# Unit 0's first layer as four unsplit fp32 matmuls, its operands in four transfers, the first norms on VectorE

**Profiler page.** One profiled execution on the slowest core, in us unless ns is written; L12 is line 12 of the kernel. 1 busy time (PEld: TensorE's weight loads), 2 busy tenths in 40 slices (PEclk: granted clock), 3 DMA queues, 4 the chain that ended last, 5 costly groups with the idle time before them and its releaser, 6 DMA issues.

```text
span 1410.2 us, 24737 instructions
## 1 busy us (share of the span) xinstructions
PE 1399.8 (99%) x6154; PEld 1156.5 (82%) x6154; DVE 1223.8 (87%) x1414; ACT 1063.0 (75%) x1546; POOL 534.8 (38%) x1014
## 2 busy tenths in 40 slices
PE   8999999999999999999999999999999999999998
PEld 6888888888888888888888888888888888888887
DVE  7898888888988888889888888888888988888885
ACT  5777777777777777777777777777777777777777
POOL 4524424334243343342433434424334244343330
PEclk9999999999999999999999999999999999999999
DMA  9999999999999999999999999999999999999996
GB/s 375 424 418 408 408 409 406 413 406 404 411 408 413 410 405 414 408 412 407 408 412 408 405 419 405 411 408 408 412 407 408 413 408 415 412 403 414 406 410 254
DMA packets 84395, 571.41 MB, mean 405 GB/s; under 512 B 9376, under 2 KB 9632, under 8 KB 19360
## 3 DMA queue, kind: packets, MB, share of 16 engines
q1 hardware_dynamic: 84384, 571.28, 99.8%
HBM read 302.81 MB, written 268.44 MB: 405 GB/s over the span
## 4 chain that ended last, share of the span: by engine, by line
PE 98%; ACT 1%; POOL 1%; DMA 0%; issue 0%; ACTq 0%; POOLq 0%
PE h_psum L352 16%; PE h_psum L350 16%; PE h_psum L351 16%; PE y_psum L412 16%; PE y_psum L410 16%; PE y_psum L411 16%; ACT y_out L461 0%; DMA lead_raw<-lead 0%; POOL rinv L215 0%; PE y_psum L388 0%; PE y_psum L392 0%; ACT h_hi L447 0%; ACT h_raw L449 0%; POOL rinv L222 0%; PE y_psum L396 0%
## 5 line engine op out<-in xcount | busy, mean ns | idle before, releaser
L461 ACT ACTIVATE y_out<-y_psum,norm_now 128x512 f32<-128x512 f32 x1024 | 713.4, 789 | 2.6 <-PE y_psum L396 2.6
L278 DVE TENSOR_TENSOR x_lo<-x_raw,x_hi 128x1024 fp32r<-128x1024 f32 x508 | 622.5, 1225 | 17.6
L447 ACT ACTIVATE h_hi<-h_psum,norm_now 128x512 fp32r<-128x512 f32 x256 | 199.7, 780 | 336.3 <-PE h_psum L352 328.0
L412 PE MATMUL y_psum<-h_hi,w_lo 128*128 128x512 f32 x1020 | 396.7, 389 | 0.0
L411 PE MATMUL y_psum<-h_lo,w_hi 128*128 128x512 f32 x1020 | 396.7, 389 | 0.0
L410 PE MATMUL y_psum<-h_hi,w_hi 128*128 128x512 f32 x1020 | 396.7, 389 | 0.0
L352 PE MATMUL h_psum<-x_hi,w_lo 128*128 128x512 f32 x1016 | 395.2, 389 | 0.0
L350 PE MATMUL h_psum<-x_hi,w_hi 128*128 128x512 f32 x1016 | 395.2, 389 | 0.0
L351 PE MATMUL h_psum<-x_lo,w_hi 128*128 128x512 f32 x1016 | 395.2, 389 | 0.0
L276 DVE CAST x_hi<-x_raw 128x1024 fp32r<-128x1024 f32 x508 | 348.8, 687 | 0.0
L225 POOL TENSOR_TENSOR norm_now<-par_now,rinv 128x5 f32<-128x5 f32 x62 | 36.8, 593 | 745.8 <-ACT y_out L461 745.8
(11 more groups left out here) (52 smaller groups left out, 401.9 us busy)
## 6 DMA issues: line engine op xcount, KB each, us to landing
x_raw<-x SPq DMA_DIRECT2D x254, 1024.0 KB, 10.1
out<-y_out SPq DMA_DIRECT2D x254, 1024.0 KB, 8.2
w_raw<-weights SPq DMA_DIRECT2D x63, 512.0 KB, 10.6
out<-y_out SPq DMA_DIRECT2D x7, 256.0 KB, 2.7
x_raw<-x SPq DMA_DIRECT2D x2, 512.0 KB, 7.4
par<-params SPq DMA_DIRECT2D x1, 775.0 KB, 15.6
lead_raw<-lead SPq DMA_DIRECT2D x1, 665.0 KB, 4.3
lead_raw<-lead SPq DMA_DIRECT2D x1, 640.0 KB, 5.5
```

The source lines that it names most:

```text
L278: dve.tensor_tensor(x_lo[:, slot, cols], x_raw[:, slot, cols], x_hi[:, slot, cols].bitcast(F32), ALU.subtract).then_inc(x_split, 1)
L412: pe.matmul(acc, wl, hh[:, cols], start=False, stop=True)\
L447: act.activation(h_hi[:, slot, :], h_psum[:, slot, :], ACT_FN.Relu, **norm(0, w_slot)).then_inc(h_done, 1)
L461: act.activation(y_out[:, slot, chunk(j)][:, cols], y_bank(j, n)[:, cols], ACT_FN.Sigmoid, **norm(1 + j, w_slot)).then_inc(y_done, 1)
```

**Timings so far.**

| | before |
|---|---|
| time, median of 3 (lowest, highest) | 1411.48 us (1411.34, 1411.52) |
| profiled execution: its time, its span | 1412.01 us, 1410.2 us |
| TensorE busy (L350 to L352, L410 to L412: 389 ns of one, overlapping) | 1399.8 us, 99% |
| VectorE busy | 1223.8 us, 87% |
| ScalarE busy | 1063.0 us, 75% |
| GpSimd busy | 534.8 us, 38% |
| DMA | 571.41 MB, mean 405 GB/s |
| VectorE, half a unit's x: high part (L276), low part (L278) | 687 ns, 1225 ns |
| VectorE, h_lo (L285) | 691 ns |
| VectorE, a channel's weights: high part (L257), low part (L259) | 687 ns, 1225 ns |
| ScalarE, h_hi (L447), h_raw (L449), one y_out (L461) | 780, 771, 789 ns |
| first transfer of `lead_raw` (665 KB), second (640 KB), issue to landing | 4.3 us, 5.5 us |

**Computes.**

```python
# x (2048, 512, 64), W1 (64, 128, 512), W2 (64, 512, 128)
h = einsum('bdc,cid->bci', x, W1) + b1
h = (h - m1) * (g1 * rsqrt(v1 + 1e-5)) + be1
h = relu(h)
y = einsum('bci,cdi->bcd', h, W2) + b2
y = (y - m2) * (g2 * rsqrt(v2 + 1e-5)) + be2
out = sigmoid(transpose(y, (0, 2, 1)))
```

**Change tried.**

- Layer 1 of unit 0 is four fp32 matmuls on the raw operands. Splits of unit 0's x are left out; its W1 is still split, for units 1 to 3.
- `lead_raw` comes in four transfers, one per chunk j, each 128 rows of 2560 B (one chunk of W1 and one of x). The parameters of channels 0 and 1 come in a transfer of their own, issued by ScalarE.
- VectorE computes the norms of channels 0 and 1, with ScalarE's Sqrt and a reciprocal and one correction step; ScalarE loads the table for Sqrt and then the one for Sigmoid.
- The warm-up matmuls read a constant, not a tile that VectorE sets.
- ScalarE makes the high part of the first half of unit 2's x, and unit 2's x comes in two transfers.
- VectorE makes h_lo of unit 1 ahead of the first half of unit 3's x (behind it before); unit 5's x is issued ahead of the rest of the parameters.

```diff
         rinv = sb("rinv", [P, W_SLOTS, GROUPS])
         fix = sb("fix", [P, W_SLOTS, GROUPS])
         norm_now = sb("norm_now", [P, W_SLOTS, 2, GROUPS])
-        warm = sb("warm", [P, P + NB], BF16)
+        dve_fix = sb("dve_fix", [P, 2, W_SLOTS, GROUPS])
+        dve_veps = sb("dve_veps", [P, W_SLOTS, GROUPS])
+        dve_root = sb("dve_root", [P, W_SLOTS, GROUPS])
+        dve_rinv = sb("dve_rinv", [P, W_SLOTS, GROUPS])
         table = sb("table", [P, 1])
 
         h_psum = ctx.enter_context(nc.psum_tensor("h_psum", [P, H_SLOTS, NB], F32))
         y_psum = ctx.enter_context(nc.psum_tensor("y_psum", [P, J, NB], F32))
         spare_psum = ctx.enter_context(nc.psum_tensor("spare_psum", [P, NB], F32))
 
-        lead_loaded = [sem(f"lead_loaded{n}") for n in range(HALVES)]
+        lead_loaded = [sem(f"lead_loaded{j}") for j in range(J)]
+        par_first = sem("par_first")
         x1_loaded = [sem(f"x1_loaded{n}") for n in range(HALVES)]
+        x2_loaded = [sem(f"x2_loaded{n}") for n in range(HALVES)]
         w0_loaded = sem("w0_loaded")
         x_loaded = [sem(f"x_loaded{s}") for s in range(X_SLOTS)]
         w_loaded = [sem(f"w_loaded{s}") for s in range(W_SLOTS)]
         out_stored = [sem(f"out_stored{s}") for s in range(X_SLOTS)]
         par_rest = sem("par_rest")
-        warm_set = sem("warm_set")
+        dve_step = sem("dve_step")
+        veps_set = sem("veps_set")
+        table_loaded = sem("table_loaded")
+        root_set = sem("root_set")
         consts_set = sem("consts_set")
         norm_step = sem("norm_step")
         norm_mid = sem("norm_mid")
...
         def half_cols(n):
             return slice(n * HC, (n + 1) * HC)
 
-        def lead_weights(n):
-
-            at = LP + n * LEAD_PART
-            return lead_raw[:, at:at + LW]
-
-        def lead_x(j):
-
-            n, m = divmod(j, J // HALVES)
-            at = LP + n * LEAD_PART + LW + m * NB
-            return lead_raw[:, at:at + NB]
+        def pair(n):
+            return slice(n * J // HALVES, (n + 1) * J // HALVES)
 
         def x_fill(g, k):
 
-            return U_BODY // X_SLOTS * g + k // X_SLOTS + (0 if k % X_SLOTS < 2 else 1)
+            return U_BODY // X_SLOTS * g + k // X_SLOTS + (0 if k % X_SLOTS < 3 else 1)
 
         def y_bank(j, n):
 
...
                         sp.wait_ge(y_done, J * (unit + 1))
                         sp.dma_start(out[unit, :, :], y_out[:, slot, :]).then_inc(out_stored[slot], DMA)
 
-            first = slice(0, LP + LEAD_PART)
-            second = slice(LP + LEAD_PART, LP + HALVES * LEAD_PART)
-            sp.dma_start(lead_raw[:, first], lead[:, first]).then_inc(lead_loaded[0], DMA)
-            sp.dma_start(lead_raw[:, second], lead[:, second]).then_inc(lead_loaded[1], DMA)
+            for j in range(J):
+                sp.dma_start(lead_raw[:, j, :], lead[j, :, :]).then_inc(lead_loaded[j], DMA)
             for n in range(HALVES):
                 sp.dma_start(x_raw[:, 1, half_cols(n)], x[1, :, half_cols(n)]).then_inc(x1_loaded[n], DMA)
             sp.dma_start(w_raw[:, 0, FW:], weights[0, :, FW:]).then_inc(w0_loaded, DMA)
-            load_x(2, 2)
+            for n in range(HALVES):
+                sp.dma_start(x_raw[:, 2, half_cols(n)], x[2, :, half_cols(n)]).then_inc(x2_loaded[n], DMA)
             load_x(3, 3)
             load_weights(1, 1)
             load_x(4, 0)
+            sp.wait_ge(first_x_split, J)
+            load_x(5, 1)
             sp.dma_start(par[:, W_SLOTS:, :, :], params[:, W_SLOTS:, :, :]).then_inc(par_rest, DMA)
-            sp.wait_ge(first_x_split, 2 * J)
-            load_x(5, 1)
             bodies(sp, body)
 
             for s in range(X_SLOTS):
...
                     step(pool.tensor_tensor(f, f, v, ALU.mult))
                     step(pool.tensor_tensor(f, f, three_halves, ALU.add))
                     step(pool.tensor_tensor(r, r, f, ALU.mult))
-                if free is not None:
-                    pool.wait_ge(y_done, free)
+                pool.wait_ge(y_done, free)
                 step(pool.tensor_tensor(scale, gamma, r, ALU.mult))
                 step(pool.tensor_tensor(f, b, mean, ALU.subtract))
                 pool.tensor_tensor(f, f, scale, ALU.mult).then_inc(norm_mid, 1)
                     return
                 for slot in range(W_SLOTS):
                     channel = CH_PER_BODY * g + W_SLOTS + slot
-                    at = FIRST_STEPS + NORM_STEPS * (channel - W_SLOTS)
+                    at = NORM_STEPS * (channel - W_SLOTS)
                     kinds = par_now[:, slot:slot + 1, :, :]
                     pool.tensor_copy(kinds, par[:, bass.ds(channel, 1), :, :]).then_inc(norm_step, 1)
                     pool.wait_ge(norm_step, at + 1)
-                    set_norm(kinds, slice(slot, slot + 1), at + 1, channel, J * Q * (channel - W_SLOTS + 1))
+                    set_norm(kinds, slice(slot, slot + 1), at + 1,
+                             channel - W_SLOTS + 1, J * Q * (channel - W_SLOTS + 1))
 
             for n, value in enumerate((EPS, -0.5, 1.5)):
                 pool.memset(consts[:, n, :, :], value).then_inc(consts_set, 1)
             pool.wait_ge(consts_set, 3)
-            pool.wait_ge(lead_loaded[0], DMA)
-            set_norm(lead_raw[:, 0:LP].rearrange("p (c k n) -> p c k n", c=W_SLOTS, k=KINDS),
-                     slice(0, W_SLOTS), 0, 1, None)
...
                 dve.tensor_tensor(w_lo[:, slot, :], w_raw[:, slot, :], w_hi[:, slot, :].bitcast(F32),
                                   ALU.subtract).then_inc(w_split, 1)
 
-            def first_weights(n, raw, cols):
-
-                dve.tensor_copy(w_hi[:, 0, cols], raw).then_inc(w0_hi, 1)
+            def first_norms():
+
+                done = [0]
+
+                def step(instruction):
+
+                    done[0] += 1
+                    instruction.then_inc(dve_step, 1)
+                    dve.wait_ge(dve_step, done[0])
+
+                b, gamma, beta, mean, var = (par[:, 0:W_SLOTS, n, :] for n in range(KINDS))
+                scale, bias = (norm_now[:, :, n, :] for n in range(2))
+                v, r = dve_veps[:, :, :], dve_rinv[:, :, :]
+                f, shift = (dve_fix[:, n, :, :] for n in range(2))
+                dve.tensor_scalar_add(v, var, EPS).then_inc(veps_set, 1)
+                dve.tensor_tensor(shift, b, mean, ALU.subtract).then_inc(dve_step, 1)
+                done[0] = 1
+                dve.wait_ge(root_set, 1)
+                step(dve.reciprocal(r, dve_root[:, :, :]))
+                step(dve.tensor_tensor(f, r, r, ALU.mult))
+                step(dve.tensor_tensor(f, f, v, ALU.mult))
+                step(dve.tensor_scalar(f, f, -0.5, 1.5, ALU.mult, ALU.add))
+                step(dve.tensor_tensor(r, r, f, ALU.mult))
+                step(dve.tensor_tensor(scale, gamma, r, ALU.mult))
+                step(dve.tensor_tensor(shift, shift, scale, ALU.mult))
+                dve.tensor_tensor(bias, shift, beta, ALU.add).then_inc(norms_set, 1)
+
+            def first_weights(n):
+
+                raw = lead_raw[:, pair(n), 0:inter]
+                hi, lo = (t[:, 0, n * LW:(n + 1) * LW].rearrange("p (j i) -> p j i", j=J // HALVES)
+                          for t in (w_hi, w_lo))
+                dve.tensor_copy(hi, raw).then_inc(w0_hi, 1)
                 dve.wait_ge(w0_hi, n + 1)
-                dve.tensor_tensor(w_lo[:, 0, cols], raw, w_hi[:, 0, cols].bitcast(F32),
-                                  ALU.subtract).then_inc(w0_split, 1)
-
-            def first_x_low(slot, j, raw):
-
-                dve.tensor_tensor(x_lo[:, slot, chunk(j)], raw, x_hi[:, slot, chunk(j)].bitcast(F32),
+                dve.tensor_tensor(lo, raw, hi.bitcast(F32), ALU.subtract).then_inc(w0_split, 1)
+
+            def first_x_low(j):
+
+                dve.tensor_tensor(x_lo[:, 1, chunk(j)], x_raw[:, 1, chunk(j)], x_hi[:, 1, chunk(j)].bitcast(F32),
                                   ALU.subtract).then_inc(first_x_split, 1)
+
+            def x_low(unit, slot, half):
+                cols = half_cols(half)
+                dve.wait_ge(x_hi_done, HALVES * (unit - 2) + half + 1)
+                dve.tensor_tensor(x_lo[:, slot, cols], x_raw[:, slot, cols],
+                                  x_hi[:, slot, cols].bitcast(F32), ALU.subtract).then_inc(x_split, 1)
 
             def split_x(unit, slot, half):
                 cols = half_cols(half)
                 dve.tensor_copy(x_hi[:, slot, cols], x_raw[:, slot, cols]).then_inc(x_hi_done, 1)
-                dve.wait_ge(x_hi_done, HALVES * (unit - 2) + half + 1)
-                dve.tensor_tensor(x_lo[:, slot, cols], x_raw[:, slot, cols],
-                                  x_hi[:, slot, cols].bitcast(F32), ALU.subtract).then_inc(x_split, 1)
+                x_low(unit, slot, half)
 
             def split_h(unit, slot, free):
                 dve.wait_ge(h_done, 2 * (unit + 1))
...
             def body(g, first=False, last=False):
                 for k in range(U_BODY):
```

(90 more changed lines are left out.)

**After the run.** New time over old: 0.9985, so close to no change.

The changed kernel takes 1409.45 us (median of 20 runs, 1408.75 to 1410.61); the kernel before took 1411.53 us beside it (1411.34 to 1412.62). The ratio is 0.9985, 95% interval 0.9979 to 0.9991: 2.1 us or 0.15% faster. That lies in the range of the prediction, 1.45 us above its 1408.0. The prediction had given 0.62 to a gain of over 0.2% and 0.35 to one within 0.2%; the less likely of the two came.

The account below looks back on a forecast made before the run. TensorE's unbroken matmul stream was taken as the bound, so only its start could move: layer 1 of unit 4 at 27.8 us instead of 31.41, 3.6 us gained, giving 1408.0 us, range 1406.9 to 1410.0.

Parts of the forecast that it names:

- the gain could only come from the start: TensorE runs matmuls back to back from about 20 us, so only starting that stream earlier pays; 3.6 us gained.
- GpSimd's first norms held the start up: Before the first layer 2, ScalarE stands 4.2 us and TensorE 2.7 us for them; VectorE's replacement ends well before 9 us.
- the unsplit fp32 matmuls would not be the limit: Layer 1 of unit 0: unsplit fp32 gives TensorE more work, but while it only waits for unit 1; no size given.
- VectorE's chain would then end last: VectorE's splits up to channel 1's weights: ready at 27.7 us, wanted by TensorE at 26.8, a wait of 0.9 us.
- the start of that chain: Unit 1's low parts on VectorE still hang on their transfer and end at 12.8 us.
- one scenario of the prediction: First layer 2 on TensorE: a slow stretch there alone leaves a gain near 2 us; no chance of its own.
- The fear of the clock: TensorE's start stays at 1.2 GHz, first layer 2 ends at 21.4 against 20.7: 1412.2 us; slower by over 0.2%: 0.03.

**Why the prediction held, and where its size was off.**

- **That the gain could only come from the start was right.** TensorE is busy 1399.8 us before and 1399.7 after; the time moved from 1411.53 to 1409.45 us, and what moved is the start of layer 1 of unit 4, from 31.41 to 29.48 us, behind which TensorE never stops. In the profiles of all eight kernels the time less that start is 1380.6 to 1380.7 us.
- **That GpSimd's first norms held the start up was right, and they are the cause of the gain.** Before, ScalarE waited 4.2 us for them and TensorE then 2.7. In the kernel before with four of the norms' steps left out, and nothing else changed, the first h_hi starts at 12.12 and not 14.05 us, and the time falls from 1411.78 to 1410.39 us, 1.4 us of gain where the whole change gave 2.1. With ten short VectorE instructions in their place (3.95 to 6.05 us) the wait is gone. What the other parts of the change are worth alone was not tried; that VectorE's new order is one that pays rests on the 0.8 us for which TensorE waits for unit 1's h_lo in the kernel with the shorter norms, a wait that the changed kernel doesn't have.
- **That the unsplit fp32 matmuls would not be the limit was right for this kernel, with less room than it seems.** The first two take 3.27 us together, the last two 1.12 us each, and the last ends at 10.1 us, 0.5 us ahead of unit 1's x. In two kernels in which TensorE got unit 0's operands in pairs, and late (at 5.14 and 6.21 us), all or most of the four ran at the slow pace of 1.7 us each, ended at 11.2 and 13.0 us, and were what the start waited for.
- **That VectorE's chain would then end last was right.** The chain that ended last runs over VectorE from 11.3 to 29.4 us, and TensorE waits 0.6 us for channel 1's weights (0.9 forecast). The links measured 4.8 and 9.9 us where 4.9 and 10.0 were summed.
- **The step that failed is the start of that chain.** The prediction took over from the kernel before that unit 1's low parts end at 12.8 us, as their transfer would land as before. They end at 14.7 in the profile: the first half of unit 1's x is cast from 10.62 us on and not from 8.71. In two variants of the changed kernel whose medians are the same (1409.51 us without the second table load, 1409.40 us with the parameters inside the first transfer) the cast starts at 9.81 and 9.84 us, in executions 0.8 us faster than the profiled one of the change; so some 1.1 us are the kernel's and 0.8 us that execution's. The cause is the number of transfers ahead of it. With unit 0's operands in two transfers and not four, all else as in the change, x is cast from 8.35 us, layer 1 of unit 4 starts at 27.21 us (27.8 forecast), and the time is 1407.98 us against 1411.78 before, 3.8 us gained. Row length is a minor matter: with two transfers of the change's 2560 B rows the cast starts at 8.62 us (1408.36 us), with four of 5120 B rows at 10.12 (1410.19 us). Neither the second table load nor the separate transfer of the parameters matters, by the two medians above.
- **How the number of transfers does it is only half shown.** Part is the later issue: each further transfer occupies SyncE's queue for some 0.4 us, and 0.6 us for those of four with 5120 B rows. The first half of unit 1's x is issued at 2.60 us and not at 1.66, with four long-row transfers at 3.27. With two transfers, and with four of long rows, 6.7 to 6.9 us pass from issue to cast, so in that last kernel the later issue accounts for all of it. With four of 2560 B rows it is 8.0 us in the profile of the change and 7.2 in the two variants: from 4 to 8 us the DMA moves 1.02 MB and not 1.40, and single packets, 0.10 us as a rule, took up to 2.6 us there by the trace's records. With two transfers the rate dips too, but from 6 us on. By the bytes moved till then, either dip begins about when the queue's third transfer is served; with four long-row transfers the rate is low from 3 us on (292 GB/s, then 207 to 246) and no packet takes over 0.5 us from there. What makes the rate dip was not tried. The Trainium skill ("DMA: Bandwidth & Descriptors", section Bandwidth) has the rule to batch transfers to at least 1 MiB for 75% of peak. In direction the runs agree, 640 KB against 320 KB apiece; the first transfers of 1 MB were not tried.
- **A smaller part of the miss is a mix of two executions.** The prediction took 3.6 us off the median of 1411.48 us, but read the start of 31.41 us that it began from in an execution of 1412.01 us. By the 1380.7 us above, layer 1 of unit 4 at 27.8 us means 1408.5 us and not 1408.0. That is 0.5 of the 1.45 us; the late x, 1.1 us less the 0.2 us by which the chain's links came out shorter, is the other 0.9 (my estimate, from the starts in the profiles).
- **That the gain came near 2 us is luck for one scenario of the prediction.** It had said that a slow stretch of TensorE in the first layer 2 alone would leave about that. The gain was 2.1 us, but the first layer 2 ran at a granted 1.00, and the late x was the reason.
- **The fear of the clock was not borne out.** The prediction's way to a slower kernel was sixteen matmul passes of unit 0, then all of unit 1 and the first layer 2, at 1.2 GHz. In the change only about the first half of those sixteen was slow (two matmuls in 3.27 us, the other two in 1.12 us each), and the first layer 2 ran at a granted 1.00. Without the second table load the clock did fall to 0.50 between 11 and 14 us, and the time stayed at 1409.51 us: TensorE was free for layer 1 of unit 4 at 28.58 us, and VectorE's weights came at 28.61.
- **The wider spread has a likely source that was only argued.** The changed kernel's runs lie 1.9 us apart and those before 1.3, most of them within 0.5; its start now hangs on the landing of unit 1's x (cast from 9.81, 9.84 and 10.62 us in three like kernels whose executions took 1409.38, 1409.40 and 1410.20 us) and not on a row of fixed GpSimd steps. No second profile of the same kernel shows it.

**What to carry to other kernels.**

A transfer's landing time read from the old trace holds only while the transfers ahead of it stay as they are: cutting two into four moved the next one by 1.1 to 1.9 us with nearly the same bytes. Cut the first loads only if the engine that uses the pieces is on the path; here TensorE used the early pieces and then waited for unit 1 anyway, so the cut bought nothing and cost 1.5 us. Take a gain that was read from a trace off the time of the execution that was traced: here it lay 0.5 us above the median. When one wait is removed, add up the next chain link by link, as its sum held within 0.1 us per stretch here.

**What the runs showed of the hardware.**

- The unsplit fp32 matmuls of the kernel after, in its timeline, the first two and the last:

```profile
3.79 3.27 PE L384 MATMUL h_psum<-lead_raw 128*128 128x512 f32 x4
...
9.00 1.12 PE L384 MATMUL h_psum<-lead_raw 128*128 128x512 f32 x2 [0.41 <-DMA lead_raw<-lead]
```

  The last shows as two records, 1.12 us together at a granted 1.00. An fp32r pass lasts 0.39 us and the next starts after 0.227, so 0.16 us of the 1.12 is the tail of the pipeline, and the 0.96 left is 4.2 such passes: about four, where the split form needs three and the splits besides. At the slow pace the count comes out exactly: with four long-row transfers a record starts every 0.86 us, two to a matmul, and in the kernel before an fp32r pass starts every 0.43 us between 6.4 and 9 us.
- The printed clock of 1.00 is no reading ahead of the profile's first clock record. In the kernel before, passes start 0.43 us apart up to 9.4 us and 0.23 from 9.7 on, and its first record, of 1.00, begins at 9.6 us; in 17 to 18 us, where the record says 0.50, they are 0.43 apart again. So from 6.4 us to shortly before the first record TensorE ran at the pace of 1.2 GHz, though the column says 1.00.
- ScalarE's second table load took 1.28 us, and leaving it out changed neither the DMA rate nor the time (169 GB/s from 5 to 6 us without it, 151 with it). The Trainium skill ("ScalarE: Activation LUTs", section What ACT_TABLE_LOAD costs) says that the load copies a backing slot inside the engine and takes about 1283 ns; the trace agrees with the duration, and a load that needs no transfer fits what the run showed.
- From 30 to 1400 us the DMA of the kernel after moves 408 GB/s with packets always under way (a busy share of 1.00), and x of a unit lands in 10.5 us late in the run, 10.4 before: starting TensorE's stream 1.9 us earlier cost nothing there.
